# The mix of a fused attention and feed-forward block: three products of rounded and rest parts, and z's statistics behind the weights

**Trace summary.** How to read it: one execution, slowest core, us unless ns; L and a number is a source line. 1 busy time by engine, 2 the same in 40 slices (tenths; PEclk the granted TensorE clock), 3 DMA queues, 4 the chain that set the end, 5 groups by cost and what they waited for, 6 DMA issues and landing times.

```text
span 301.3 us, 5024 instructions
## 1 busy us (share of the span) xinstructions
PE 287.2 (95%) x1572; PEld 241.6 (80%) x1572; DVE 238.4 (79%) x683; ACT 179.1 (59%) x292; POOL 120.0 (40%) x155
## 2 busy tenths in 40 slices
PE   6989898999999999999999999999999999999990
PEld 4579767889888888889887888889888888777990
DVE  4796978976888698976888698976888678757754
ACT  2569523776455834776455834776455834686980
POOL 2544245134733256134733255134733244113602
PEclk9799999999999999999999999999999999999997
DMA  6900020010200001010200011010200011000011
GB/s 161 382 9 3 0 70 2 1 36 3 70 0 26 9 26 43 0 35 0 70 0 20 15 29 41 0 35 0 70 0 0 0 36 34 0 2 0 3 35 39
DMA packets 14000, 9.83 MB, mean 33 GB/s; under 512 B 898, under 2 KB 13060, under 8 KB 13988
## 3 DMA queue, kind: packets, MB, share of 16 engines
q1 hardware_dynamic: 13600, 9.45, 10.2%
q10 hardware_dynamic: 388, 0.22, 0.3%
HBM read 7.57 MB, written 2.10 MB: 32 GB/s over the span
## 4 chain that ended last, share of the span: by engine, by line
PE 80%; DVE 9%; POOL 2%; issue 2%; ACT 2%; DMA 2%; SPq 1%; DVEq 0%; POOLq 0%; ACTq 0%
PE bank L404 26%; PE bank L405 25%; PE bank L377 8%; PE bank L387 4%; DMA x_in<-in_x 2%; PE bank L360 2%; PE bank L364 2%; PE bank L351 2%; DVE x_hat L758 2%; PE bank L467 1%; PE bank L395 1%; DVE bn_x L747 1%; POOL rstd_x L1066 1%; PE bank L328 1%; PE bank L329 1%
## 5 line engine op out<-in xcount | busy, mean ns | idle before, releaser
L653 ACT ACTIVATE gelu_t<-bank,vec 128x512 f32<-128x512 f32 (+1 forms) x72 | 47.3, 657 | 52.6 <-PE bank L405 52.3
L404 PE MATMUL bank<-h_hi,ffn_hi 128*128 128x512 f32 (+1 forms) x180 | 66.2, 377 | 0.5 <-DVE h_lo L873 0.5
L405 PE MATMUL bank<-h_lo,ffn_hi 128*128 128x512 f32 (+1 forms) x180 | 64.8, 369 | 0.0
L404 PE MATMUL bank<-g_hi,ffn_hi 128*128 128x512 f32 (+1 forms) x144 | 51.9, 370 | 0.0
L405 PE MATMUL bank<-g_lo,ffn_hi 128*128 128x512 f32 (+1 forms) x144 | 51.7, 369 | 0.0
L645 ACT ACTIVATE silu_h<-bank,vec 128x512 f32<-128x512 f32 (+1 forms) x36 | 23.0, 641 | 29.0 <-PE bank L405 28.9
L404 PEld LDWEIGHTS bank<-h_hi,ffn_hi 128*128 128x128 f32 x180 | 33.8, 188 | 7.3 <-issue 1.0
L405 PEld LDWEIGHTS bank<-h_lo,ffn_hi 128*128 128x128 f32 x180 | 33.8, 188 | 5.1
L887 DVE TENSOR_TENSOR h_lo<-gelu_t,h_hi 128x512 fp32r<-128x512 f32 (+1 forms) x36 | 26.7, 760 | 12.7 <-ACT h_hi L655 12.6
L1096 POOL TENSOR_SCALAR h_hi<-silu_h 128x512 fp32r<-128x512 f32 (+1 forms) x36 | 26.1, 725 | 21.9 <-DVE silu_h L867 21.9
L404 PEld LDWEIGHTS bank<-g_hi,ffn_hi 128*128 128x128 f32 x144 | 27.0, 188 | 5.3 <-issue 0.2
(11 more groups left out here) (127 smaller groups left out, 572.2 us busy)
## 6 DMA issues: line engine op xcount, KB each, us to landing
ffn<-in_ffn_w SPq DMA_DIRECT2D x5, 512.0 KB, 8.3
x_res<-in_x SPq DMA_DIRECT2D x8, 256.0 KB, 3.1
x_in<-in_x SPq DMA_DIRECT2D x7, 256.0 KB, 2.8
out_x<-y_out SPq DMA_DIRECT2D x7, 256.0 KB, 2.4
att<-in_att_w SPq DMA_DIRECT2D x1, 320.0 KB, 4.8
ffn<-in_ffn_w SPq DMA_DIRECT2D x1, 256.0 KB, 9.0
out_x<-y_out SPq DMA_DIRECT2D x2, 128.0 KB, 2.6
hot<-in_one_hot ACTq DMA_DIRECT2D x1, 128.0 KB, 3.1
```

What stands on the lines that cost most here:

```text
L404: pe.matmul(ps, ffn_hi[:, w], hi, start=start, stop=False)
L405: return pe.matmul(ps, ffn_hi[:, w], lo, start=False, stop=stop)
L653: act.activation(gelu_t[:, m, s], bank[b0 + m][:, s], ACT.Gelu, scale=col(scale + m))
```

**Old kernel.**

- median of 3 runs: 305.64 us (305.60 to 305.66)
- profiled execution: 303.19 us, span 301.3 us, granted clock 0.988
- TensorE busy: 287.2 us (95%)
- VectorE busy: 238.4 us (79%)
- ScalarE busy: 179.1 us (59%)
- GpSimd busy: 120.0 us (40%)
- mix (L377), all chunks: 29.1 us

**Task.**

```python
x = x + layernorm(attention(layernorm(x)))
x = x + layernorm(ffn(layernorm(x)))

# attention(x): groups of 32 tokens
normed = layernorm(x, g, b)
v, gate = split(silu(normed @ W_h + b_h))            # 256 columns each
quad_q, lin_q, quad_k, lin_k = heads(silu(normed @ W_qk + b_qk))
attn = relu(quad_q @ quad_k.T / 32 + rel_pos_bias) ** 2   # within a group
quad_out = attn @ v
lin_out = lin_q @ (lin_k.T @ v / 256)                # over the row
return (gate * (quad_out + lin_out)) @ W_out + b_out + x

# ffn(x): ternary weights, one scale per output
h = silu(x @ w1.T * s1) * (x @ w2.T * s2)            # 128 -> 512
h = gelu(h @ h1.T * sh1); h = gelu(h @ h2.T * sh2)   # 512 -> 512
return h @ w3.T * s3                                 # 512 -> 128
```

**Modification.**

`mix` takes v and the weights as rounded (hi) and rest (lo) parts and adds three float32r products, hi by hi, hi by lo and lo by hi, in place of one float32 product. ScalarE makes v's rounded part with a second activation, the other-tile weights rounded, and a rounded copy of the same-tile weights; VectorE makes the rests of both kinds of weights, GpSimd the rest of v. On TensorE the turn of z comes after the scores, on VectorE z's statistics come after the weights and their rests. The scratch tile of a check on the weights now lies in a buffer of the feed-forward part, and its writer waits for an attention step.

```diff
--- before.py
+++ after.py
@@ -93,7 +93,6 @@
         ffn = sb("ffn", [P, FFN_COLS])
         ffn_hi = sb("ffn_hi", [P, FFN_COLS], F32R)
         low_halves = ffn[:, :].bitcast(U16).rearrange("p (n h) -> p n h", h=2)[:, :, 0]
-        scratch = sb("scratch", [P, FFN_COLS], BF16)
         vec = sb("vec", [P, VEC_COLS])
         ident = sb("ident", [P, P])
         hot = sb("hot", [BUCKETS, GROUP * GROUP])
@@ -129,13 +128,16 @@
         xt_lo = sb("xt_lo", [P, CHUNK], F32R)
         qk_t = sb("qk_t", [P, CHUNK])
         v_tok = sb("v_tok", [P, TILES, HID])
+        v_hi = sb("v_hi", [P, TILES, HID], F32R)
+        v_lo = sb("v_lo", [P, TILES, HID], F32R)
         gate_t = sb("gate_t", [P, KH, CHUNK])
         head_t = sb("head_t", [P, 4, CHUNK])
         sim_b = sb("sim_b", [P, TILES, P])
         attn = sb("attn", [P, TILES, P])
 
-        weights = sb("weights", [P, ROWS, 4, P])
-        same_tile, other_tile = weights[:, :, 0:4:3, :], weights[:, :, 1:3, :]
+        same_w = sb("same_w", [P, ROWS, 2, P])
+        w_hi = sb("w_hi", [P, ROWS, 4, P], F32R)
+        w_lo = sb("w_lo", [P, ROWS, 4, P], F32R)
         gated_t = sb("gated_t", [P, KH, CHUNK])
         y_att = sb("y_att", [P, TILES, DIM])
         y_hat = sb("y_hat", [P, TILES, DIM])
@@ -147,6 +149,7 @@
         x1t_lo = sb("x1t_lo", [P, CHUNK], F32R)
         silu_h0 = sb("silu_h0", [P, 2 * KF, CHUNK])
         silu_t, h0 = silu_h0[:, 0:KF, :], silu_h0[:, KF:2 * KF, :]
+        scratch = silu_h0[:, :, :].rearrange("p m n -> p (m n)").bitcast(BF16)
         rel_picked = silu_h0[:, 0:2, :].rearrange("p m n -> p (m n)").rearrange(
             "p (q k) -> p q k", k=GROUP)
         rel_all = silu_h0[:, 2:4, :].rearrange("p m n -> p (m n)").rearrange(
@@ -216,6 +219,8 @@
         qk_set, v_set, gate_set = sem("qk_set"), sem("v_set"), sem("gate_set")
         quad_heads, lin_heads = sem("quad_heads"), sem("lin_heads")
         same_ps, same_set, other_ps, other_set = sem("same_ps"), sem("same_set"), sem("other_ps"), sem("other_set")
+        v_lo_set, same_hi_set, same_lo_set, other_lo_set = (
+            sem("v_lo_set"), sem("same_hi_set"), sem("same_lo_set"), sem("other_lo_set"))
         sim_ps, sim_biased, attn_set = sem("sim_ps"), sem("sim_biased"), sem("attn_set")
         mix_ps, gated_set = sem("mix_ps"), sem("gated_set")
         proj_ps, y_att_set, y_hat_set, x1_set, x1_hat_set = (
@@ -367,17 +372,20 @@
 
             def mix(i, blocks=range(KH)):
 
-                pe.wait_ge(v_set, 2 * i + 2)
-                pe.wait_ge(other_set, i + 1)
+                pe.wait_ge(v_lo_set, 2 * i + 2)
+                pe.wait_ge(other_lo_set, i + 1)
                 for k in blocks:
                     pe.wait_ge(gate_set, KH * i + k + 1)
                     for r in range(ROWS):
-                        pe.wait_ge(same_set, ROWS * i + r + 1)
+                        pe.wait_ge(same_lo_set, ROWS * i + r + 1)
                         for t in range(2):
-                            last = pe.matmul(bank[B_GATE[k]][:, r * ROW:(r + 1) * ROW],
-                                             v_tok[:, 2 * r + t, k * P:(k + 1) * P],
-                                             weights[:, r, 2 * t:2 * t + 2, :].rearrange("p a q -> p (a q)"),
-                                             start=(t == 0), stop=(t == 1))
+                            ps = bank[B_GATE[k]][:, r * ROW:(r + 1) * ROW]
+                            hi, lo = (v[:, 2 * r + t, k * P:(k + 1) * P] for v in (v_hi, v_lo))
+                            by_hi, by_lo = (w[:, r, 2 * t:2 * t + 2, :].rearrange("p a q -> p (a q)")
+                                            for w in (w_hi, w_lo))
+                            pe.matmul(ps, hi, by_hi, start=(t == 0), stop=False)
+                            pe.matmul(ps, hi, by_lo, start=False, stop=False)
+                            last = pe.matmul(ps, lo, by_hi, start=False, stop=(t == 1))
                     last.then_inc(mix_ps, 1)
 
             def project_out(i):
@@ -552,9 +560,9 @@
                         last_layer(f, [KF - 1], with_lo)
                         project_v(i + 1, range(TILES // 2, TILES))
                         pe.wait_ge(qk_set, i + 2)
-                        turn_z(f, range(TILES), B_TOK)
                         similarities(i + 1)
                         linear_scores(i + 1)
+                        turn_z(f, range(TILES), B_TOK)
                         project_gate(i + 1, [1])
                         turn_x1_hat(i)
                         mix(i + 1)
@@ -604,6 +612,8 @@
             def activations_v(i, halves=range(2)):
                 for n in halves:
                     act.wait_ge(v_ps, 2 * i + n + 1)
+                    act.activation(v_hi[:, 2 * n:2 * n + 2, :].rearrange("p t d -> p (t d)"),
+                                   bank[B_V[n]][:, :], ACT.Silu)
                     act.activation(v_tok[:, 2 * n:2 * n + 2, :].rearrange("p t d -> p (t d)"),
                                    bank[B_V[n]][:, :], ACT.Silu).then_inc(v_set, 1)
 
@@ -619,8 +629,13 @@
 
             def weigh_other_tile(i):
                 act.wait_ge(other_ps, i + 1)
-                act.mul(other_tile, bank[B_OTHER][:, :].rearrange("p (r t q) -> p r t q", r=ROWS, t=2),
+                act.mul(w_hi[:, :, 1:3, :], bank[B_OTHER][:, :].rearrange("p (r t q) -> p r t q", r=ROWS, t=2),
                         1.0 / ROW).then_inc(other_set, 1)
+
+            def round_same_tile(i):
+                for r in range(ROWS):
+                    act.wait_ge(same_set, ROWS * i + r + 1)
+                    act.copy(w_hi[:, r, 0:4:3, :], same_w[:, r, :, :]).then_inc(same_hi_set, 1)
 
             def round_ffn(p):
                 a, b = FFN_PIECES[p]
@@ -684,6 +699,7 @@
             activations_v(0)
             round_x_hat(1)
             weigh_other_tile(0)
+            round_same_tile(0)
             round_ffn(1)
             act.wait_ge(lin_heads, 1)
             act.wait_ge(quad_heads, 1)
@@ -691,6 +707,7 @@
             round_ffn(2)
             for p in range(3, len(FFN_PIECES)):
                 round_ffn(p)
+            act.wait_ge(sim_biased, 1)
             sum_ffn_low(0)
             sum_ffn_low(1)
             activations_v(1, [0])
@@ -701,6 +718,7 @@
             weigh_other_tile(1)
             sum_ffn_low(5)
             activations_gate(1)
+            round_same_tile(1)
             round_x1_hat(0)
 
             def step(i, ahead):
@@ -719,6 +737,7 @@
                     activations_v(i + 1)
                     activations_gate(i + 1, [0])
                     weigh_other_tile(i + 1)
+                    round_same_tile(i + 1)
                     activations_gate(i + 1, [1])
                     round_x1_hat(i)
 
@@ -818,9 +837,21 @@
                 dve.wait_ge(attn_set, i + 1)
                 for r in range(ROWS):
                     dve.scalar_tensor_tensor(
-                        same_tile[:, r, :, :],
+                        same_w[:, r, :, :],
                         bank[same_bank(i)][:, r * ROW:(r + 1) * ROW].rearrange("p (t q) -> p t q", q=P),
                         1.0 / ROW, attn[:, 2 * r:2 * r + 2, :], ALU.mult, ALU.add).then_inc(same_set, 1)
+
+            def low_other_tile(i):
+                dve.wait_ge(other_set, i + 1)
+                dve.scalar_tensor_tensor(
+                    w_lo[:, :, 1:3, :], bank[B_OTHER][:, :].rearrange("p (r t q) -> p r t q", r=ROWS, t=2),
+                    1.0 / ROW, w_hi[:, :, 1:3, :].bitcast(F32), ALU.mult, ALU.subtract).then_inc(other_lo_set, 1)
+
+            def low_same_tile(i):
+                for r in range(ROWS):
+                    dve.wait_ge(same_hi_set, ROWS * i + r + 1)
+                    dve.tensor_tensor(w_lo[:, r, 0:4:3, :], same_w[:, r, :, :],
+                                      w_hi[:, r, 0:4:3, :].bitcast(F32), ALU.subtract).then_inc(same_lo_set, 1)
 
             def gate_mix(i):
                 for k in range(KH):
@@ -949,6 +980,8 @@
             low_x_hat(1)
             square_relu(0)
             weigh_same_tile(0)
+            low_other_tile(0)
+            low_same_tile(0)
             x_normalize(0)
             quadratic_heads(1)
             gate_mix(0)
@@ -958,7 +991,9 @@
             y_normalize(0)
             add_x(0)
             weigh_same_tile(1)
+            low_other_tile(1)
             x1_statistics(0)
+            low_same_tile(1)
             x_normalize(1)
             dve.wait_ge(lo_ps, 1)
             dve.reduce_sum(lo_total[:, :], bank[B_SPARE][0:1, 0:len(FFN_PIECES)], AX_X).then_inc(lo_total_set, 1)
@@ -1006,10 +1041,12 @@
                 low_gelu2(f, 3)
                 if ahead:
                     quadratic_heads(i + 1)
-                    z_statistics(f)
                     bias_similarities(i + 1)
                     square_relu(i + 1)
                     weigh_same_tile(i + 1)
+                    low_other_tile(i + 1)
+                    low_same_tile(i + 1)
+                    z_statistics(f)
```

(10 more changed lines are left out.)

**After the run.** New time over old: 1.104, so slower.

The changed kernel took 337.27 us, median of four runs (335.35 to 339.32), against 305.62 us before (305.45 to 305.66) on the same chip: a ratio of 1.104, 95% interval 1.097 to 1.111. The profiled execution took 339.32 us, the longest of the four, with a span of 337.5 us against 301.3.

The account below looks back on a forecast made before the run. The prediction took TensorE, busy 95% of the span, to bound the loop. To 305.6 us it added 6 x 4.1 = 24.6 for the boundaries and 2 for the prologue: 332 us, 8 times in 10 between 325 and 341.

Parts of the forecast that it names:

- the main cause: VectorE in the loop: rests of the weights, then z's statistics, come before z_hat and x1t_lo, which ends at 148.7 us.
- the prologue: Ahead of the loop: two longer weight chains, given 2 us in all.
- 4.1 us more for each of six steps: At six loop boundaries: 3.1 us waiting for x1t_lo plus about 1 us for later gated products; 24.6 us in all.
- 1.44 and 2.92: VectorE: rests of other-tile scores 0.68 us and same-tile weights 0.76 us; z's statistics to finished rstd_ffn 2.92 us.
- save 0.8 us in each mix: TensorE's mix: 24 single-pass products need about 2.85 us in place of 3.62 us for eight full float32 products.
- the path over x1t_lo: Next layer on TensorE waits for x1t_lo, ready at 148.7 us; it began at about 145.6 and loses 3.1 us.
- 1 us by later gated products: x statistics and gate product come after x1t_lo, so first gated products come about 1 us later relative to TensorE, by estimate.
- The clock in the loop: TensorE: a lower granted clock after the new idle gaps could add some us, not counted in the sum.

**Why the prediction was right, and where its steps failed.**

The forecast was 332 us, between 325 and 341, with 0.95 for slower; 337.3 us was measured. The direction and the main cause were right. The sum came out 5 us short, mainly for one term of it, the prologue.

**The main cause.** In the loop z_hat, the normalized output of the feed-forward part, comes later, since VectorE now has to do more, one after the other, before it, and nothing behind z_hat has slack to take the delay up. A step, from one z_hat to the next, went from 33.86 to 38.26 us; the forecast had 4.1 us more for each of six steps, 4.4 were measured between the z_hats. In the profiled executions the whole loop grew by 24.8 us, of 36.2 in all; the forecast had 24.6 for it. Both halves of the change pay for it, each shown alone: with only the order of z's work changed the step was 37.04 us and the kernel 322.4 us; with only the mix as three products, the order put back, it was 36.46 us and 326.0 us (303.9 before in both comparisons).

The delay can be read between two starts on VectorE, that of the same-tile weights and that of z_hat (means of five steps): 0.67 us before, 1.94 with the products alone, 3.62 with the order alone, 4.89 with both. So the rests of the weights put 1.3 us ahead of z_hat, and z's statistics with the inverse root on GpSimd 2.95 us; the forecast had 1.44 and 2.92. Up to the start of the weights nothing grew in the changed kernel: from the turn of x_hat on TensorE (the transposition with which a chunk's attention part begins) it is 20.2 us, against 20.4.

The forecast had TensorE save 0.8 us in each mix. That set the length of the old mix's record, 3.62 us, against distances of starts. From the start of the mix to that of the next layer it took 3.27 us before and 2.95 with the products alone, where no operand of that layer was waited for: 0.3 us saved.

**Why a late z_hat costs its full length.** TensorE had hardly a gap in the loop before, and from z_hat to the turn of the next x_hat it needed 12.79 us. VectorE and GpSimd need about 13.2 us for what hangs on z_hat in that stretch; this is what the order alone, the products alone and both together show (13.21, 13.21, 13.20). So there was no slack behind z_hat. The delay arises in the other stretch, from that turn to the next z_hat: 21.06 us before, 23.84 with the order alone, 23.18 with the products alone, 25.11 with both. It stays in the step in full. The 0.4 us that the first stretch grew appears in the first rest of a gated product (h_lo, on VectorE): it took 1.09 us in place of 0.69, beside a rounding on GpSimd that before came only when h_lo was under way.

**The step that failed: the path over x1t_lo.** x1t_lo is the rest of x1, turned, which the first feed-forward layer takes. The forecast let TensorE lose 3.1 us by waiting for it and 1 us by later gated products. The wait is there, 2.06 us a step, 12.7 us in all. But with x1t_lo made ahead of z_hat it disappeared, TensorE waited 2.20 us for the first gated product instead, and the kernel took 337.4 us, the same. The wait shows where the delay surfaces. What carries it on is the pair of VectorE and GpSimd: in five kernels with GpSimd's order unchanged in the loop (before and after, each half of the change alone, and x1t_lo first), GpSimd rounded the first gated product 5.90 to 5.93 us after z_hat began, behind y_out, the copy of x1 and the root for x. I had treated GpSimd's queue as free. That this queue alone sets the step isn't shown, though: with the rounding ahead of the root it came after 5.30 us, but x_hat had to wait for its root and the kernel took 345.0 us; with y_out and the copy out of the way it came after 5.04 us, but y_out then held up VectorE's h_lo, and the kernel took 336.9 us. Each repair moved the wait and none shortened the step. That the forecast's 4.1 us came so near is in part luck, as its last 1 us was an estimate and its 3.1 us went over a path that did not bind.

**A cost that was left out: the two engines in each other's way.** The rest of v, on GpSimd, runs beside VectorE's attn (the squared scores). attn took 0.69 us without it, 0.99 us in the changed kernel and 1.52 us with the products alone. This is some 0.8 of the 1.5 us by which the products alone cost more per step than the experiment's forecast had. In the changed kernel it costs nothing: attn ended there before the scores that the weights need as well, and VectorE waited 0.35 us for these. This is the larger reason why the two halves together (4.4 us) cost less than their sum (3.2 + 2.6); the other is that the 0.4 us behind z_hat are paid once.

**The term that was mis-sized: the prologue.** The forecast gave it 2 us. The loop's first feed-forward product came 9.9 us later in the profiled run, and 8.2 and 8.8 us later in two other kernels with the same prologue. The first mix began 4.7 us later and the second another 4.4 us.

- Of the 4.7 us, 1.4 lie ahead of the change's work and vary between runs: the kernel with only z's order changed, whose prologue is the old one, is 1.3 us late at the same place. The rests ahead of the mix take 1.3 us. The other 2.0 are four small operations on VectorE (the position bias, rel_bias), which took 2.77 us in place of 0.73 while GpSimd made the rest of v (20.37 to 22.88 us). In four of the seven kernels with three products the rest of v came earlier and these operations took under 0.8 us, but an x_hat operation took 1.3 us or more in place of 0.34 beside it.
- Of the 4.4 us, 1.9 are the four operations that normalize y (y_hat, on VectorE), which took 3.06 us in place of 1.12, again beside the rest of v. The others are the rests of the weights with x1's statistics between them.
- Then the clock: TensorE had been idle for 4.2 us, the granted clock fell from 1.00 to 0.50, the lower of its two levels (1.2 GHz of 2.4), and the second mix took 4.95 us. With 16 products without use in the idle time the clock stayed at 1.00, the stretch from the second mix to the loop was 2.0 us shorter, and the kernel took 334.4 us. The Trainium skill, in "TensorE: Matmul & The Clock Gate", Part 1 on the clock gate, gives these two rates as the gate's two states; the trace agrees, with 0.50 and 1.00 in whole stretches.

**The clock in the loop, feared in the forecast, cost nothing.** After the idle 2.06 us it fell to 0.50 in three of six steps, for 3.4 us. Steps with and without such a fall took the same: 38.32, 38.30, 38.31, 38.08 and 38.31 us, with falls at the start of the second, third and fourth of them. TensorE was waiting for the others anyway. With the products alone it waited less, and the one step with such a fall took 36.76 us in place of 36.37 to 36.39.

**What to carry to other kernels.**

An engine that is busy all the time can hide that the others have no slack behind it: measure the distance from a late operand (z_hat here, 12.79 us beside a chain of 13.2 us) to where its followers are wanted, over every engine's queue, before anything is put in front of it. The longest wait in the profile (12.7 us for x1t_lo here) isn't necessarily the cost; make its operand early, and if the wait changes its name and the time stays, look for the queue that all variants have in common. Work that is moved to a half-idle engine (GpSimd at 40%) may be paid by the engine that shares memory access with it: the rest of v on GpSimd lengthened small VectorE operations by 2.0 and 1.9 us in the prologue. When an operation takes several times its usual length and the profile names no releaser, look at what the other engine runs in the same microsecond.

**What the runs showed of the hardware that was not expected.**

- Some VectorE and GpSimd operations on SBUF hold each other up entirely. With y_out on GpSimd from 174.19 to 175.48 us, a VectorE subtraction of 128 x 512 that started at 174.25 ended at 176.03, 1.78 us in place of 0.68: it ended 0.55 us after the other. attn beside v_lo shows the same: v_lo ended at 118.60, attn at 119.14, 1.52 us in place of 0.69. It goes the other way too: in the changed kernel attn ran to 159.87, and the v_lo that GpSimd began at 159.28 took 1.73 us in place of 1.27. The Trainium skill, in "SBUF — State Buffer", section "SBUF: two separate sides", calls the port pair of the two engines "an exclusive lock, not a bandwidth split", held for a whole instruction; these rows agree. VectorE operations with one operand in a bank of PSUM were not held: sim_b took 0.69 us beside v_lo (158.15 and 158.05 us), x1t_lo 0.68 beside y_out. Nor was a reduction that reads SBUF: rel_group took 1.21 us beside v_lo with the products alone (18.72 and 18.68 us) and 1.20 without it in the changed kernel.
- The four y_hat operations in the prologue took 3.05 or 3.06 us in all seven kernels with three products, and 1.12 us in the two without. The chain of waits names no releaser for the 1.2 us between the first and the second, which it calls issue. The single operations, changed kernel, show what it is:

```profile
37.08 1.30 POOL L1139 TENSOR_TENSOR v_lo<-v_tok,v_hi 128x512 fp32r<-128x512 f32 x1
37.14 1.32 DVE L777 TENSOR_SCALAR y_hat<-y_att,mv_att,rstd_att 128x128 f32<-128x128 f32 x1 [0.24 <-POOL rstd_att L1103]
...
38.34 1.27 POOL L1139 TENSOR_TENSOR v_lo<-v_tok,v_hi 128x512 fp32r<-128x512 f32 x1
...
38.39 1.30 DVE L777 TENSOR_SCALAR y_hat<-y_att,mv_att,rstd_att 128x128 f32<-128x128 f32 x1
```

  Each of the first two y_hat begins 0.05 us after a v_lo on GpSimd and ends 0.1 us after it; the third and fourth, with GpSimd idle, take 0.34 us. It is so in all seven kernels. So an operation that reads a single 128 x 128 tile from SBUF, with a column for the mean and one for the root, is held as well. That the 1.9 us go when the rest of v is made elsewhere was not tried.
- The kernel before was timed at 302.55 to 305.82 us beside these experiments and at 305.45 to 305.66 beside the change, so ratios, not differences across chips, are what can be compared.
